# Identity fill behind the log decays, and gate exponentials and first Silu ahead of the row copies, in a gated delta-rule layer with experts

**Profiler page.** One profiled execution on the slowest core, in us unless ns is written; L12 is line 12 of the kernel. 1 busy time (PEld: TensorE's weight loads), 2 busy tenths in 40 slices (PEclk: granted clock), 3 DMA queues, 4 the chain that ended last, 5 costly groups with the idle time before them and its releaser, 6 DMA issues.

```text
span 2384.7 us, 53886 instructions
## 1 busy us (share of the span) xinstructions
PE 2324.8 (97%) x20046; PEld 1777.4 (75%) x20046; DVE 1973.6 (83%) x3426; ACT 1327.8 (56%) x4125; POOL 1179.1 (49%) x1198
## 2 busy tenths in 40 slices
PE   6899999999999999999999999999999999987998
PEld 3677877777777777777778777777777777775665
DVE  5888888888888888888888888888888888864665
ACT  3565556665556665566655566665566655652110
POOL 3465555555555555555655655555555555541000
PEclk8999999999999999999999999999999999998999
DMA  4011100111111111011111111111010110010000
GB/s 136 28 54 37 48 34 37 45 37 54 36 46 36 47 37 55 29 36 46 37 55 37 46 37 46 37 54 37 28 54 28 54 37 29 27 70 18 18 10 18
DMA packets 32099, 98.46 MB, mean 41 GB/s; under 512 B 4320, under 2 KB 9824, under 8 KB 31584
## 3 DMA queue, kind: packets, MB, share of 16 engines
q1 hardware_dynamic: 31840, 95.02, 11.3%
HBM read 92.39 MB, written 2.62 MB: 40 GB/s over the span
## 4 chain that ended last, share of the span: by engine, by line
PE 76%; POOL 11%; issue 8%; DVE 3%; ACT 1%; POOLq 0%; DMA 0%; SPq 0%; DVEq 0%; ACTq 0%
PE bank L915 15%; PE bank L939 8%; PE bank L1055 8%; PE bank L952 5%; PE bank L527 4%; PE bank L1013 4%; PE bank L1040 4%; PE bank L962 3%; PE bank L972 3%; PE bank L1001 3%; PE bank L1023 3%; PE bank L1039 3%; PE bank L1046 2%; PE bank L565 2%; PE bank L978 2%
## 5 line engine op out<-in xcount | busy, mean ns | idle before, releaser
L1173 DVE SCALAR_TENSOR_TENSOR conv<-bank,cw_all,conv 128x511 f32<-128x511 f32 (+2 forms) x768 | 565.9, 744 | 16.4 <-ACT conv L1080 7.2
L915 PE MATMUL bank<-xT,w_kh 128*128 128x512 f32 x1024 | 548.5, 618 | 2.3 <-ACT sqj L1102 2.3
L1209 DVE TENSOR_TENSOR N<-bank,lev 128x512 f16<-128x512 f32 x384 | 261.9, 682 | 163.5 <-PE bank L962 163.5
L844 POOL TENSOR_SCALAR_AFFINE_SELECT mhiT<-m32T 128x512 f16<-128x512 f32 x128 | 78.9, 638 | 490.3 <-DVE m32T L1185 490.3
L1125 ACT ACTIVATE X<-bank 128x512 f16<-128x512 f32 x384 | 227.9, 594 | 162.7 <-PE bank L972 157.3
L1080 ACT ACTIVATE conv<-bank,cw_all 128x512 f32<-128x512 f32 x256 | 176.0, 687 | 206.1 <-PE bank L915 206.1
L1055 PE MATMUL bank<-wo,ogT 128*128 128x256 f32 x1024 | 279.8, 396 | 0.0
L939 PE MATMUL bank<-w_kh,xT 128*128 128x256 f32 x1024 | 271.5, 388 | 0.5 <-ACT vals L1115 0.5
L1121 ACT ACTIVATE zs<-bank 128x512 f32<-128x512 f32 x128 | 76.5, 597 | 288.3 <-PE bank L939 288.3
L972 PEld LDWEIGHTS bank<-N,XT 128*128 128x128 f16 x3072 | 122.9, 98 | 127.9 <-DVE N L1209 109.3
L871 POOL TENSOR_TENSOR ms<-ms,epsq 128x8 f32<-128x8 f32 x64 | 12.7, 199 | 406.5 <-ACT og L1140 406.5
(11 more groups left out here) (163 smaller groups left out, 5605.1 us busy)
## 6 DMA issues: line engine op xcount, KB each, us to landing
egb<-rows SPq DMA_DIRECT2D x64, 512.0 KB, 3.7
ecb<-rows SPq DMA_DIRECT2D x64, 512.0 KB, 3.7
w_kh<-w_heads SPq DMA_DIRECT2D x16, 768.0 KB, 6.0
wo_raw<-w_out SPq DMA_DIRECT2D x16, 256.0 KB, 6.3
xT<-x_cols SPq DMA_DIRECT2D x4, 512.0 KB, 5.6
qT<-x_rows SPq DMA_DIRECT2D x4, 512.0 KB, 3.5
xT<-gate_up SPq DMA_DIRECT2D x1, 2048.0 KB, 8.1
out<-og SPq DMA_DIRECT2D x4, 512.0 KB, 2.9
```

The costliest lines, as they stand in the source:

```text
L915: mm = pe.matmul(PB[j % 2][:, :], w[:, k, g * P:(g + 1) * P], xT[:, k, b * SEQ:(b + 1) * SEQ], start=(k == 0), stop=(k == KT - 1))
L1173: dve.scalar_tensor_tensor(conv[:, g, m:], PB[j % 2][:, 0:SEQ - m], cw_all[:, head, g * TAPS + 3 - m:g * TAPS + 4 - m], conv[:, g, m:], op ...
L1209: dve.tensor_tensor(blocks(N[:, i], i, 0), packed(IB[1 - i % 2], i), blocks(lev[:, 1 + i:2 + i, :], i, 0).broadcast_to(shape), ALU.mult).t ...
```

**Starting point.**

- median of 3 runs: 2387.56 us (2385.25 to 2388.07)
- profiled execution: 2386.43 us, span 2384.7 us, mean granted clock 0.988
- TensorE matmul, busy: 2324.8 us (97%)
- VectorE busy: 1973.6 us (83%)
- ScalarE busy: 1327.8 us (56%)
- GpSimd busy: 1179.1 us (49%)
- TensorE busy in 16 to 24, 24 to 30, 30 to 36, 36 to 42 us: 3.78, 3.92, 2.04, 4.04 us
- granted clock in those stretches: 0.99, 0.50, 0.78, 0.50
- TensorE busy in 80 to 110 us: 30.00 us
- VectorE's operations on the gates, us each: L325 0.77, L326 1.52, L329 0.49, L330 1.25, L331 1.51, L333 1.52, L335 1.41
- VectorE's operations on beta, us each: L338 3.34, L340 0.69, L344 0.69

**Reference program.**

```python
# L0 attention: gated delta rule, B=4, S=512, hidden 256, 16 key heads, 32 value heads, DK=DV=128
mixed = silu(causal_conv(x @ w_qkv, conv_w))          # q, k, v; q and k repeated for 2 value heads each
z, b, a = x @ w_z, x @ w_b, x @ w_a
beta = sigmoid(b)
g = -exp(A_log) * softplus(a + dt_bias)               # log decay
q, k = l2norm(q) * DK ** -0.5, l2norm(k)
def step(state, q_t, k_t, v_t, g_t, b_t):
    state = state * exp(g_t)
    delta = (v_t - k_t @ state) * b_t
    state = state + outer(k_t, delta)
    return state, q_t @ state
o = scan(step) * silu(z)
x = layernorm(x + (rmsnorm(o) * gamma) @ w_out)
# then: 8 routed experts, top 2, and a shared one (silu(h @ gate) * (h @ up)) @ down, and
x = layernorm(x + experts(rmsnorm(x)))
```

**Modification.**

`fill_n` and `scale_wo(0)` now wait on GpSimd for the twelfth count of `s_gates`, the one by which the log decays are ready. On ScalarE the three exponentials of the cumulated decays follow at once, and the two row copies are in a function of their own that runs after the first Silu of body 0.

```diff
             act.activation(ec_col, bank[2][:, :], ACT.Exp).then_inc(s_gact, 1)
+            for i, what in enumerate((Q_EG, Q_KEYS, Q_EEND)):
+                act.wait_ge(s_cum, i + 1)
+                act.activation(scalars_of(what), bank[2 + i][:, :].rearrange("p (n x) -> p n x", x=CELLS),
+                               ACT.Exp).then_inc(s_gact, 1)
+
+        def rows_scalar(act):
             act.wait_ge(s_rowz, 1)
             for i, skip in enumerate((1, 0)):
                 act.wait_ge(s_rowp, i + 1)
                 act.activation(row_t[i][:, :, skip:], bank4(bank[5 + i])[:, :, skip:], ACT.Copy).then_inc(s_row, 1)
-            for i, what in enumerate((Q_EG, Q_KEYS, Q_EEND)):
-                act.wait_ge(s_cum, i + 1)
-                act.activation(scalars_of(what), bank[2 + i][:, :].rearrange("p (n x) -> p n x", x=CELLS),
-                               ACT.Exp).then_inc(s_gact, 1)
@@ gpsimd
+            pool.wait_ge(s_gates, 12)
             fill_n()
             scale_wo(0)
@@ scalar
                 if n == 0 and (name, i) == ("tap", 0):
                     decays_scalar(act)
+                if n == 0 and (name, i) == ("silu", 0):
+                    rows_scalar(act)
```

**After the run.** New time over old: 0.9969, so close to no change.

The changed kernel takes 2379.11 us (median of 6 runs, 2378.10 to 2380.81), the kernel before beside it 2386.40 us (6 runs). The ratio is 0.9969, 95% interval 0.9956 to 0.9982: 0.31% faster, 7.3 us (4.3 to 10.5). The profiled execution took 2380.81 us, with a span of 2379.1 us and a mean granted clock of 0.989; TensorE is busy 2324.4 us, where it was 2324.8: of the 5.6 us between the two spans 5.2 are idle time of TensorE (59.9 us before, 54.7 after). From 110 to 2100 us it is idle for about 1.0 us in both, so the difference lies ahead of and behind this steady part.

The account below looks back on a forecast made before the run. TensorE, busy 97% of the span, was taken to bound the kernel from about 80 us on. The next convolution starting near 32.1 instead of 36.80 us gave 2387.6 - 4.7, about 2382.8 us, range 2379.5 to 2386.5.

Parts of the forecast that it names:

- The fill slows five gate operations by about 0.7 us each, and the decays come 3.4 us earlier: VectorE's chain to the log decays: without GpSimd's identity fill beside it, decays ready near 22.6 us instead of 25.95.
- The decay matmuls would again run at half clock and end near 27.8 us: TensorE behind the log decays: matmuls that ran at half clock after 6.30 us of idling end 3.4 us earlier.
- The two row copies, now behind the first Silu, would be paid back in full, 1.1 us, before the next tap of the convolution: ScalarE: Silu ends about 30.3 us instead of 36.19; copies then cost 1.1 us, next convolution starts near 32.1, not 36.80.
- The moved fill collides with the operations on beta and is just hidden: VectorE, fill beside the reciprocal and two more SBUF operations: free near 32 us, collision just hidden, could cost 1 us.
- The hold of more than 5 us: Moved fill holds reciprocal and beta products that long, clock rises later: about 2390 us; chance of slower 0.08.
- Later clock steps move a microsecond either way: TensorE's clock after the ramp: its later steps may shift the time by a microsecond, faster or slower.
- A lead in the ramp is carried to the end: TensorE bounds the kernel from about 80 us on, so a gain before that should reach the end as a shift.

**Why the forecast had the right side and too small a gain.**

The forecast was about 2382.8 us, within 2379.5 to 2386.5, as 4.7 us off 2387.6. The kernel took 2379.1 us, just below that range, and gained 7.3 us. So 1.2 us of the miss are the start of the sum: six runs of the kernel before have the median 2386.4, where the forecast had that of three. The other 2.6 us are the gain. The interval of the gain (4.3 to 10.5 us) holds 4.7, so what shows which steps failed are the traces.

**What made the kernel faster.** Three things, all in the first 40 us. The largest is that VectorE's gate operations no longer wait for GpSimd's identity fill: with the fill moved, the operation L326 took 0.68 us instead of 1.52, and the decay matmuls (TensorE's sums of the log decays along the chunk) started 3.5 us earlier. In two kernels extra matmuls kept TensorE busy, so that its clock was full at this place: with the fill at its old place the gain was 2.5 us, with the fill moved 6.5, so the move alone is worth 4.0 us (3.5 by the bare medians, 2383.27 and 2379.73 us). The second is TensorE's clock: the decay matmuls, now after 2.76 us of idling and not 6.30, ran at 2.4 GHz (granted clock 1.00 from 24 to 30 us, 0.50 before) and took 2.81 us instead of 5.08. Keeping TensorE busy in the kernel before, and nothing else, gave those 2.3 us in the trace and 2.5 us of the time (0 to 4.3 by the interval). The third is ScalarE's new order: alone it made the kernel 3.0 us faster (1.0 to 5.2); on top of the moved fill the median gain was 2.6 us larger, and with TensorE also kept busy about 1 us, which the runs do not resolve. The three do not add up: 6.5 us for the first two and 3.0 for the third stand against 7.3. VectorE, which now holds the second convolution, took 0.33 us of that from TensorE in the trace; the rest is not explained.

**The fill slows five gate operations by about 0.7 us each, and the decays come 3.4 us earlier: right in the main.** Five operations took 1.52, 1.25, 1.51, 1.52 and 1.41 us; in the changed kernel 0.68, 0.42, 0.68, 0.69 and 0.69, so 0.7 to 0.8 us less. The last of them stood beside the scaling of the output weights and not beside the fill, which moved too. The decays were ready 3.5 us earlier. The forecast took the operation of 0.77 us as the undisturbed one, but it stood beside the fill as well: with the fill at its old place it took 0.77, 1.04 and 1.55 us in three traces, with the fill moved 0.69. The Trainium skill, page "SBUF — State Buffer", section "SBUF: two separate sides", says that VectorE operations with two SBUF inputs (against a GpSimd operation that reads SBUF) or in a two-port mode share a pair of ports with GpSimd under an exclusive lock. The trace agrees as far as it goes: the first convolution, whose three operations have one input in PSUM, kept its time beside the fill (2.31 us), and the reciprocal, with one fp32 input, took 3.34 us with the fill beside it and without. One of the five slowed operations (0.42 to 1.25 us) has one tensor input too; the traces do not show in which mode it ran.

**The decay matmuls would again run at half clock and end near 27.8 us: wrong, and the main miss.** The forecast carried the 5.08 us of the old trace over, although the idle time that stood before them was about to shrink from 6.30 to 2.76 us. They took 2.81 us, so this term of the sum was 2.3 us too large. Counted from the same start of the gates, the second convolution began 6.4 us earlier where 4.7 was forecast. The full clock is not certain in each execution: with the fill moved alone, the same 2.76 us of idling were followed by a clock that fell while the matmuls ran, and they took 4.51 us:

```profile
24.00:30.00 6.00, 3.94 (x12) 1.70 (x10) 5.28 (x4) 2.80 (x6) 5.92 (x6) 0.76 0.13 40
```

(the windows of the kernel with the fill moved alone; the granted clock, 0.76, is third from the end; the changed kernel had 1.00 in this stretch.) The Trainium skill, page "TensorE: Matmul & The Clock Gate", section "Part 1: The HAM clock gate (the "warmup" mystery)", says that the gate's window runs freely and so the point of change varies from run to run, which agrees with these two traces. But with extra matmuls in that idle stretch the gain of the moved fill rose from 4.7 to 6.5 us and that of the whole change only from 7.3 to 7.4; whether that is chance too is not shown.

**The two row copies, now behind the first Silu, would be paid back in full, 1.1 us, before the next tap of the convolution: wrong for the path that mattered.** They do delay that tap, by 0.95 us. But the chain of waits of the kernel before goes from the first Silu over TensorE's transposes of the keys, ScalarE's copy of them (`kraw`) and their squares to TensorE's next projection, and there ScalarE was idle for 0.63 us. With ScalarE's new order alone, `kraw` started 2.06 us after the Silu instead of 1.84: 0.2 us was paid. This fits the 3.0 us of that kernel, whose second convolution moved by only 1.3, though its interval (1.0 to 5.2 us) holds 1.3 as well.

**The moved fill collides with the operations on beta and is just hidden: nearly right.** The reciprocal was not held. The two products behind it (L340 and L344) took 1.14 and 1.41 us instead of 0.69 each, and VectorE was ready for the second convolution 0.95 us after its tap had ended (31.13 against 30.18 us). Of that 0.33 us reached TensorE, which waited that long for the query Silu. The hold of more than 5 us, named as the way to a slower kernel, did not come.

**Later clock steps move a microsecond either way: too small.** From its second convolution at 31 us to the third load of output weights at 160 us the changed kernel lost 2.2 us of a lead of 6.4, with granted clocks of 0.58 from 42 to 50 us and 0.66 from 70 to 80, where the kernel before had 0.86 and 0.92. Counted from the start of the gates, by the same GpSimd operations in both traces, the lead was still 6.6 us at 62.5 us and 4.1 at 83.3, so the loss lies in that stretch, where the clock was the lower one (0.83 and 0.66 against 1.00 and 0.92). The same change with three extra matmuls early lost nothing on that way. Which of the two an execution meets may be chance; only traces of single executions bear on it, so this stays open. The profiled execution of the change was the slowest of its six, which fits a loss above the usual.

**A lead in the ramp is carried to the end: right.** From 163 to 1863 us the lead of the changed kernel went only from 3.44 to 3.73 us. The 1.9 us that its trace gains later lie in the hand-over to the experts, which the change does not touch; why they are gained is not shown.

**What to carry to other kernels.**

When a change shortens an idle stretch of TensorE, ask again at which clock the matmuls behind it run: here that was worth 2.3 us, beside 3.5 us for the waits themselves. A GpSimd fill that nobody needs soon should stand beside VectorE work that a trace shows unhindered (here operations that read PSUM, and the reciprocal), not beside a serial chain of operations on SBUF that it holds. Having one input is not enough: one such operation went from 0.42 to 1.25 us. And here work moved on an in-order engine cost only what it added on the path that waits (0.2 us of 1.06): look for the idle time of that engine behind the new place before the full duration is charged.

**What the runs showed of the hardware.**

A reciprocal of 128x512 fp32 took 3.34 us with or without GpSimd copies beside it, while operations of two SBUF inputs of the same shape went from 0.68 to 1.52 us. How much one operation is held varies: the first of the chain took 0.77, 1.04 and 1.55 us in three traces with the fill beside it, and 0.69 without. GpSimd paid as well: the six identity copies took 7.71 us beside the gate operations (7.25 in two other traces) and 5.95 us beside the first convolution, the reciprocal and the start of the product behind it. And equal idle times of 2.76 us ahead of the same matmuls were followed by full clock in one trace and by a fall during the matmuls in another.
